# Routed expert tiles of 128 rows instead of 64, with row-major down products and the later tiles' rows read from memory

## The diff under test

Tiles have 128 slots, 8 owned and 7 spare. Two dispatches (256 slots each) form the rows of tiles 0 to 3 on the chip; the rows of tiles 4 to 14 are scattered to memory by eight indirect DMAs, read back tile by tile and transposed by TensorE. That memory is cleared in an earlier stage. Down products have the hidden rows as the stationary side and 256 columns of weights as the moving side, so their result is row-major and goes to memory after one copy. Shared down products are row-major too; the factor 1/2 of the mean moves into the hidden values. Gate weights are split in two rounded parts, and logits take one pass. Two of the shared down products stand ahead of the first dispatch, the loads of experts 6 and 7 and of the next stage's weights behind the row loads, and the last tile's down product ahead of the second shared expert.

```diff
-TILE = P // 2
-NSPARE = 15
+TILE = P
+NSPARE = 7
...
+        sp.wait_ge(self.made, 1)
+        sp.dma_start(self.rows.rearrange("(n p) d -> p n d", p=P),
+                     self.xn[:, 0, :].unsqueeze(1).broadcast_to([P, SLOTS // P, D])).then_inc(self.cleared, 16)
...
-    GROUP = 4
+    GROUP = 2
     SPAN = GROUP * TILE
+    NCHIP = 2
+    FORMED = NCHIP * GROUP
+    XROWS = 4
...
         load_expert(4)
         load_expert(5)
-        load_next(0)
-        load_next(1)
+        sp.wait_ge(px_done, NCHIP)
+        sp.wait_ge(scattered, 16 * 2 * NB)
+        for t in range(FORMED, FORMED + XROWS):
+            load_rows(t)
         sp.wait_ge(shared_down, 1)
         load_expert(6)
         load_expert(7)
+        load_next(0)
+        load_next(1)
+        for t in range(NTILES):
+            store_rows(t)
+            if t > 0 and t + FORMED + XROWS - 1 < NTILES:
+                load_rows(t + FORMED + XROWS - 1)
...
     def gpsimd(pool):
+        pool.wait_ge(slots_done, 1)
+        for n in range(2 * NB):
+            pool.indirect_dma_start(ahead.rows, bass.IndirectOffsetOnAxis(ap=slot_row[:, n:n + 1], axis=0),
+                                    ahead.xn[:, n % NB, :], None).then_inc(scattered, 16)
...
+        def row_in(t):
+            n = t - FORMED
+            act.wait_ge(row_turned, n + 1)
+            act.wait_ge(up_done, unit_of(t - FORMED) + 1)
+            act.activation(xg[t // 2 % 2][:, :, t % 2 * P:(t % 2 + 1) * P], turn_bank, ACT.Copy).then_inc(row_done, 1)
+
         def results(t):
             act.wait_ge(tile_down, t + 1)
+            if t >= 2:
+                act.wait_ge(y_stored[t % 2], 16 * (t // 2))
+            act.activation(yrow[t % 2][:], y_bank, ACT.Copy).then_inc(yrow_done, 1)
...
-        act.wait_ge(shared_down, NSH)
-        act.activation(yt[0][:], po[0][:], ACT.Copy, scale=1.0 / NSH).then_inc(yt_done, 1)
...
-                        last = pe.matmul(logit_bank[:, b * NE:(b + 1) * NE], part[:, c, s].bitcast(F32), gw[:, c, :],
+                        last = pe.matmul(mixed[:, 2 * b * NE:2 * (b + 1) * NE], part[:, c, s], ahead.gw_parts[:, c, :],
...
-            for n in range(KD):
-                d = slice(n * P, (n + 1) * P)
-                last = three_pass(pe, po[n][:], hi[:, f, d], lo[:, f, d], g_hi[e][:, f, :], g_lo[e][:, f, :],
-                                  e == 0 and f == 0, e == NSH - 1 and f == KF - 1)
+            for b in range(NB):
+                s = slice(b * P, (b + 1) * P)
+                last = three_pass(pe, sums[b], g_hi[e][:, f, s], g_lo[e][:, f, s], hi, lo,
+                                  e == 0 and f == 0 and b % 2 == 0, e == NSH - 1 and f == KF - 1 and b % 2 == 1)
...
+            for f in range(KF):
+                last = pe.matmul(y_bank, tg[t % 2][:, f, :], w[:, f, :], start=f == 0, stop=f == KF - 1)
+            last.then_inc(tile_down, 1)
+
+        def turn_row(t):
+            n = t - FORMED
+            pe.wait_ge(x_loaded[n % XROWS], 16 * (n // XROWS + 1))
+            if n > 0:
+                pe.wait_ge(row_done, n)
+            else:
+                pe.wait_ge(xg_done, NCHIP)
             for c in range(KD):
-                for f in range(KF):
-                    last = pe.matmul(y_bank[:, c, n * TILE:(n + 1) * TILE], w[:, f, c * P:(c + 1) * P], tg[n][:, f, :],
-                                     start=f == 0, stop=f == KF - 1)
-            last.then_inc(tile_down, 1)
+                last = pe.transpose(turn_bank[:, c, :], xrow[n % XROWS][:, c * P:(c + 1) * P], k.ident[:])
+            last.then_inc(row_turned, 1)
...
+        down_shared(0, 0)
+        down_shared(0, 1)
         dispatch(0)
-        for f in range(KF):
-            down_shared(0, f)
+        down_shared(0, 2)
+        down_shared(0, 3)
         turn_weights()
         for t in range(NTILES):
             up_tile(t)
             if t == 0:
                 pe.wait_ge(wt_done, 1)
-                for m in range(KD):
-                    pe.matmul(po[m][:], b3[:, m * P:(m + 1) * P], wt, start=False, stop=False)
-            if t % GROUP == 0 and t // GROUP + 1 < NGROUPS:
-                dispatch(t // GROUP + 1)
-            if t >= 3 and t % 2:
-                turn_rows((t - 3) // 2)
+                for b in range(NB):
+                    pe.matmul(sums[b], wt[:, b * P:(b + 1) * P], b3[:], start=False, stop=False)
+            if t + 1 < NCHIP:
+                dispatch(t + 1)
+            if FORMED <= t + 2 < NTILES:
+                turn_row(t + 2)
             if t > 0:
                 down_tile(t - 1)
-        up_shared(1, 0)
-        turn_rows(NPAIRS - 2)
         down_tile(NTILES - 1)
-        up_shared(1, 1)
-        turn_rows(NPAIRS - 1)
-        up_shared(1, 2)
-        up_shared(1, 3)
+        for h in range(KF):
+            up_shared(1, h)
         for f in range(KF):
             down_shared(1, f)
-        pe.wait_ge(yt_done, 2)
-        for b in range(NB):
-            for m in range(KD):
-                last = pe.transpose(back[b][:, m * P:(m + 1) * P], yt[m][:, b * P:(b + 1) * P], k.ident[:])
-            last.then_inc(back_done, 1)
```

More of the change, by code:

```diff
@@ L679, in __init__ @@
         self.gw = sb("gw", [P, KD, NE])
+        self.gw_parts = sb("gw_parts", [P, KD, 2 * NE], F32R)
         self.gb = sb("gb", [P, NE])
@@ L693, in __init__ @@
         self.spare_at = sb("spare_at", [P, NSPARE])
-        self.levels = sb("levels", [P, KF * D // P - 1])
-        self.group_at = sb("group_at", [P, -(-SLOTS // (4 * TILE))])
-        self.count_up = sb("count_up", [P, 4 * TILE])
+        self.levels = sb("levels", [P, CT // TILE - 1])
+        self.group_at = sb("group_at", [P, 2])
+        self.count_up = sb("count_up", [P, 2 * TILE])
         self.end = k.end["ca_"]
@@ L700, in __init__ @@
         self.xt_hi, self.xt_lo = late("xt_hi", [P, NB, D], F32R), late("xt_lo", [P, NB, D], F32R)
+        self.rows = k.nc.dram_tensor("moe_rows", (SLOTS, D), F32).ap()
         self.outs = k.nc.dram_tensor("moe_outs", (SLOTS, D), F32).ap()
-        self.made = sem("made")
+        self.made, self.cleared = sem("made"), sem("cleared")
+        self.gwh_done = sem("gwh_done")
         self.raw_loaded, self.small_loaded, self.zeroed = [sem(f"raw_loaded{e}") for e in range(NSH)], sem("small_loaded"), sem("zeroed")
@@ L724, in loaded @@
     def loaded(self, sp):
+        sp.wait_ge(self.cleared, 16)
         sp.wait_ge(self.small_loaded, 16 * 4)
@@ L735, in constants @@
             pool.memset(self.rank[:, e:e + 1], float(NE - e))
+        pool.memset(self.xn[:, 0, :], 0.0).then_inc(self.made, 1)
         strict = self.xn[:, NB - 1, 0:P]
@@ L769, in norm @@
         self.ln.wait(dve, b)
+        if b == 0:
+            dve.wait_ge(self.cleared, 16)
         if b == NB - 1:
-            dve.wait_ge(self.made, 4)
+            dve.wait_ge(self.made, 5)
         self.ln.apply(dve, self.xn[:, b, :], res_tile(self.k, b), b).then_inc(self.xn_done, 1)
@@ L780, in rows_high @@
     def rows_high(self, act, b, bank):
+        if b == 0:
+            act.wait_ge(self.small_loaded, 16 * 4)
+            act.activation(self.gw_parts[:, :, 0:NE], self.gw[:], ACT.Copy).then_inc(self.gwh_done, 1)
         act.wait_ge(self.xt_done, b + 1)
@@ L790, in rows_low @@
         s = slice(b * P, (b + 1) * P)
+        if b == 0:
+            dve.wait_ge(self.gwh_done, 1)
+            dve.tensor_tensor(self.gw_parts[:, :, NE:], self.gw[:], self.gw_parts[:, :, 0:NE].bitcast(F32), ALU.subtract)
         dve.wait_ge(self.xhi_done, b + 1)
@@ L823, in mixture_of_experts @@
     next_raw = [low(f"next_raw{i}", [P, KD * IN1]) for i in range(2)]
+    xrow_space = k.space(k.end["ch_"] - 2 * NB * D * 4, "cx_")
+    xrow = [xrow_space(f"xrow{i}", [P, D]) for i in range(XROWS)]
     next_raw.append(k.space(k.end["ch_"] - 2 * NB * D * 4, "cn_")("next_raw2", [P, KD * IN1]))
@@ L837, in mixture_of_experts @@
     place = top("place", [P, NB, SPAN], F32R)
-    ts = [top(f"ts{i}", [P, KF, TILE]) for i in range(2)]
-    scratch_at = k.end["cu_"]
+    ts = top("ts", [P, KF, TILE])
     tg = [top(f"tg{i}", [P, KF, TILE]) for i in range(2)]
-    ys = top("ys", [P, KD, P])
     row_at = k.end["cu_"]
@@ L844, in mixture_of_experts @@
     wt = k.space(row_at, "ct_")("wt", [P, CT])[0:EC, :]
-    lg = top("lg", [P, NB, NE])
-    eq = top("eq", [P, NB, NE])
     assert k.end["cu_"] <= 208_216, k.end["cu_"]
-    scratch = k.space(scratch_at, "cs_")
+    scratch = k.space(row_at, "cs_")
+    lg = scratch("lg", [P, NB, NE])
+    eq = scratch("eq", [P, NB, NE])
     full = scratch("full", [P, NE, ahead.levels.shape[1]])
@@ L859, in mixture_of_experts @@
     owner = scratch("owner", [P, NSPARE])
+    assert k.end["cs_"] <= k.end["cu_"], k.end["cs_"]
     g_hi, g_lo, s1, g = [], [], [], []
@@ L877, in mixture_of_experts @@
     mixed, yb = ps("mixed", [P, CT]), ps("yb", [P, CT])
-    po = [ps(f"po{i}", [P, CT]) for i in range(KD)]
-    back = [p[:, 0:D] for p in p1 + p2]
-    logit_bank = mixed[:, 0:NB * NE]
```

(165 more changed lines are left out.)

49 lines of the change are left out of this document (14 added, 35 removed).

## The program it belongs to

```python
scores = softmax(x @ gate_w + gate_b)
weights, indices = top_k(scores, 2)                   # of 8 routed experts
glu(e) = silu(x @ w1[e] + b1[e]) * (x @ w2[e] + b2[e])  # 256 -> 512
expert(e) = glu(e) @ w3[e] + b3[e]                     # 512 -> 256
out = mean(shared expert 0, shared expert 1) + sum_k weights[k] * expert(indices[k])
```

## Baseline

| what | us |
|---|---|
| time before, median of 3 runs | 504.94 (502.82 to 505.96) |
| the profiled execution's own time | 504.42 |
| its span, slowest core (core 2) | 502.7 |
| spans of cores 0 to 7 | 482.0, 484.6, 502.7, 480.6, 501.9, 479.2, 484.9, 481.3 |
| TensorE busy on core 2 | 450.1 (90%) |
| up products of the tiles, L1371 | 19% of the chain that ended last |
| down products of the tiles, L1390 | 9% of that chain |
| dispatches, L1350 | 3% of that chain |
| logits, L1303, in that chain | 6.96 |

### Its profile

The page is one execution under the profiler, slowest core; times in us unless marked ns, Lnnn a source line. Parts: engine busy times, 40 slices in busy tenths (PEclk is TensorE's granted clock), DMA queues, the critical chain, the costliest instruction groups (busy, mean ns, idle before and its releaser), DMA issues.

```text
span 502.7 us, 7879 instructions; the slowest of 8 cores (479.2 to 502.7 us)
## 1 busy us (share of the span) xinstructions
PE 450.1 (90%) x2863; PEld 391.2 (78%) x2864; DVE 300.3 (60%) x739; ACT 210.1 (42%) x446; POOL 66.1 (13%) x97
## 2 busy tenths in 40 slices
PE   3899999698999999999999993799989799999664
PEld 2667677586899999999999982577889677999432
DVE  5687864537412227444534278658786887867494
ACT  3840577434110022343334353275354463555253
POOL 5251221001100000000000026601020500000000
PEclk9999999759855589999999997699999999999888
DMA  7910880093520000000000235500010600000001
GB/s 179 286 44 0 240 264 2 11 290 117 158 95 0 12 1 22 1 23 9 15 12 12 95 110 168 168 0 0 2 43 1 251 3 0 1 1 0 0 2 42
DMA packets 10922, 33.67 MB, mean 67 GB/s; under 512 B 3514, under 2 KB 6404, under 8 KB 8708
## 3 DMA queue, kind: packets, MB, share of 16 engines
q1 hardware_dynamic: 10500, 32.13, 20.7%
q0 software_dynamic: 384, 1.05, 0.7%
HBM read 31.14 MB, written 2.03 MB: 66 GB/s over the span
## 4 chain that ended last, share of the span: by engine, by line
PE 58%; DVE 14%; issue 4%; ACT 2%; POOL 1%; POOLq 0%; DVEq 0%; ACTq 0%
PE c_p L1371 19%; PE c_yb L1390 9%; PE c_mixed L1350 3%; PE d_pj L114 2%; PE e_sc L2191 2%; PE d_pj L115 2%; PE d_pj L116 2%; PE e_po L2220 2%; PE e_pj L114 1%; PE c_mixed L1303 1%; PE e_pj L115 1%; PE e_pj L116 1%; DVE w_attn_lo L1222 1%; PE d_pkv L1787 1%; PE c_p L114 1%
## 5 line engine op out<-in xcount | busy, mean ns | idle before, releaser
L1371 PE MATMUL c_p<-cu_xg,cw_w 128*128 128x64 f32 x480 | 56.0, 275 | 0.0
L1371 PEld LDWEIGHTS c_p<-cu_xg,cw_w 128*128 128x128 f32 x480 | 54.8, 192 | 0.0
L1371 PE MATMUL c_p<-cu_xg,cr_resident 128*128 128x64 f32 x256 | 42.9, 347 | 0.0
L1190 DVE SCALAR_TENSOR_TENSOR cu_tg<-c_p,cz_b_spare,cu_ts 128x64 f32<-128x64 f32 x60 | 12.9, 278 | 50.2 <-ACT cu_ts L993 50.2
L1371 PEld LDWEIGHTS c_p<-cu_xg,cr_resident 128*128 128x128 f32 x256 | 42.4, 262 | 0.0
L965 POOL DMA_INDIRECT cy_yg<-moe_outs,cz_slot_row x8 | 10.8, 1345 | 172.9 <-DMA moe_outs<-cu_yrow 170.8
L1190 DVE SCALAR_TENSOR_TENSOR cu_tg<-c_p,ca_b,cu_ts 128x64 f32<-128x64 f32 x32 | 6.9, 278 | 44.1 <-ACT cu_ts L993 44.1
L1390 PE MATMUL c_yb<-cu_tg,cw_w 128*128 128x64 f32 x240 | 28.7, 273 | 0.0
L993 ACT ACTIVATE cu_ts<-c_p,cz_b_spare 128x64 f32<-128x64 f32 x60 | 13.9, 314 | 35.4 <-PE c_p L1371 35.4
L1390 PEld LDWEIGHTS c_yb<-cu_tg,cw_w 128*128 128x128 f32 x240 | 28.0, 192 | 0.0
L993 ACT ACTIVATE cu_ts<-c_p,ca_b 128x64 f32<-128x64 f32 x32 | 7.4, 314 | 43.3 <-PE c_p L1371 43.3
(11 more groups left out here) (428 smaller groups left out, 1147.5 us busy)
## 6 DMA issues: line engine op xcount, KB each, us to landing
cr_resident<-in_moe_w SPq DMA_DIRECT2D x8, 1536.0 KB, 12.9
ca_raw<-in_moe_w SPq DMA_DIRECT2D x2, 1536.0 KB, 16.0
cl_next_raw<-in_attn_w SPq DMA_DIRECT2D x2, 1024.0 KB, 17.4
moe_outs<-cu_yrow SPq DMA_DIRECT2D x11, 128.0 KB, 1.7
cn_next_raw<-in_attn_w SPq DMA_DIRECT2D x1, 1024.0 KB, 5.4
cm_next_raw<-in_attn_w SPq DMA_DIRECT2D x1, 1024.0 KB, 5.6
es_wall<-in_L_xattn_Wkv SPq DMA_DIRECT2D x1, 1024.0 KB, 7.4
fw_w_raw<-in_L_ffn_w_gate SPq DMA_DIRECT2D x1, 1024.0 KB, 4.8
```

The lines of the kernel that those rows point to most:

```text
L1190: last = dve.scalar_tensor_tensor(tg[t % 2][:, f, :], p2[u % 2][:, f * TILE:(f + 1) * TILE], bias, ts[t % 2][:, f, :], ALU.add, ALU.mult)
L1371: last = pe.matmul(to[u % 2][:, f * TILE:(f + 1) * TILE], w[:, n, c, f * P:(f + 1) * P], xg[t // GROUP % 2][:, c, r], start=c == 0, stop=c ...
```

## Forecast, written ahead of the run

TensorE was taken to set the pace in the routed-tile stage. From 505 us, 54 came off for the stage and smaller savings and 20 for the slowest core's clock: 431, about 430 us, range 419 to 449.

## Timing with the edit

New time over old: 0.867, so faster.

The changed kernel takes 438.39 us (median of 4 runs, 434.85 to 446.67), against 503.98 us before (502.82 to 505.96): a ratio of 0.867, 95% interval 0.860 to 0.874. The forecast was 430 us, within 419 to 449. Medians and ranges are over all runs of a kernel, while ratios and their intervals leave out the slow ones, whose cores had a lower granted clock. In seven later runs the kernel before took 498.88 us (495.66 to 504.25): how far its slowest core falls behind differs from run to run.

The account below looks back on a forecast made before the run.

Parts of the forecast that it names:

- the flat price: Tile up products on TensorE: a pass costs the same up to 128 columns, so a 128-row tile keeps its 3.57 us.
- The stage's sum: Routed tiles: 15 x 5.33 = 80 us, plus inner dispatch 2, transposes 2.5 and last wait 1 us.
- The wait for the last tile's hidden rows: End of the routed-tile stage: a short wait, put at 1 us.
- The 0.22 us for a down pass of 256 columns: Row-major down product of a tile: 8 passes at 0.22 us each, 1.76 us.
- about 50: Routed-tile stage: predicted fall of about 50 us with 15 tiles instead of 23.
- the 4 us put down for logits, filled wait and end together: Logits in one pass, shared down products ahead of the first dispatch, no transposes at the end: some 4 us saved.
- the row loads and the later expert loads fit beside TensorE: Routed-tile stage: scatter, row loads and later expert loads should fit beside TensorE's work; no time given.
- the forecast 54: Saving subtracted from 505 us: about 50 us in the tile stage plus some 4 us more.
- all of the 20 us: Slowest core's loss from some 45 us of the tile stage at half clock; most of about 20 us expected back.
- the first reason, fuller passes: Tile stage: fuller passes make half clock less likely, helping to recover most of about 20 us on the slowest core.
- Its second reason, the filled wait: Ahead of the first dispatch: shared down products fill the wait, making half clock less likely; shares the 20 us.
- The way to 510 us: Rival in the tiles: columns set a pass's price, doubling every pass, adding 80 us, about 510 us; slower given 0.02.

## Looking back

### Why the prediction was right, and where it was off

**The main cause.** A core has 15 tiles to work through instead of 23, and a tile costs nearly the same with 128 rows as with 64. The 32 passes of its up products take 3.57 us with 64 columns and 3.57 us with 128. With 15 tiles of 64 rows in the old kernel, which left out the rows of the other eight, the median of the eight cores' spans fell from 483.3 to 439.7 us: 43.6 of the 51.8 us that the whole change took off this typical core. Of the other 8.2 us, 3.7 lie ahead of the tiles on the core measured below; no run splits the rest. With 64 of 128 columns in the up products of the changed kernel, they still took 3.52 us. The forecast read this from the durations of single passes (275 ns at 64 columns, 278 at 130, 389 at 256), and it held. It took the flat price for that of a pass's weights; that is likely, but not shown, as no run changed the weights of a pass. The Trainium skill, TensorE: Matmul & The Clock Gate, section LDWEIGHTS (loading the stationary operand), puts a weight load, in ns, at its columns over 1.2, which is 107 ns for 128 columns; the trace is near it, at 112 ns from pass to pass (3.57 us over 32).

**The stage's sum.** Forecast were 5.33 us for a tile's up and down products and 0.23 for the transposes of a row tile; measured are 3.57 + 1.73 = 5.30 and 0.22. The wait for the last tile's hidden rows, put at 1 us, was 0.9. The 0.22 us for a down pass of 256 columns came with no row behind it; it measured 1.73 / 8 = 0.216. Between the same marks on core 7, which starts its logits at 99.2 us in both kernels:

| us, core 7 | before | after | after, with the next stage's weight loads behind the stores |
|---|---|---|---|
| logits begin | 99.2 | 99.2 | 99.0 |
| first up product | 129.5 | 125.8 | 125.6 |
| last up pass begins | 262.4 | 213.8 | 208.0 |
| next stage's first transpose | 294.9 | 246.2 | 240.4 |

From the first up product to the last, core 7 needs 132.9 us before and 88.0 after, 44.9 less; with the loads moved it is 82.4, or 50.5 less, where the forecast has about 50. Ahead of the tiles 3.7 us went, close to the 4 us put down for logits, filled wait and end together. Nearly all of it can be the logits, whose products end 3.4 us earlier on TensorE; the wait filled in the old kernel alone took nothing off the median of its cores (485.1 us against 483.3). The end gave nothing: 32.5 us from the last up pass to the next stage before, 32.4 after. There the chain runs through VectorE's splitting of the next stage's weights in both kernels (four pieces of 4.6 us in all before, 2.88 and 1.22 us of L1247 after), which stands ahead of the additions whether or not transposes follow.

**The step that failed: that the row loads and the later expert loads fit beside TensorE.** TensorE waits for none of these loads, but a store does. The first tile's store stood behind 5 MB of loads in one queue and landed after 17.6 us on core 7 and 14.08 on core 3, instead of 1.7; the third tile's result waited for that buffer, TensorE stood idle for 3.75 us on core 7 (1.75 us or more on six of eight cores), and on two cores the clock fell to half behind it, so that the next up products of core 7 took 4.83 us. With the two 1 MB loads of the next stage's weights put behind the stores of tiles 5 and 7, the wait was gone and the median core took 427.4 instead of 431.5 us. This more than makes up the shortfall on the typical core: 483.3 less the forecast 54 is 429.3, and 431.5 was measured. On the slowest core, which sets the time, TensorE stood idle for only 0.22 us. The Trainium skill, DMA: Bandwidth & Descriptors, section Queues, rings and completion order, says that each DMA engine takes the descriptors of a ring in their order; the 17.6 and 14.08 us behind the loads agree with it.

**The slowest core: right in kind, too hopeful in size.** The forecast gave back all of the 20 us that two cores lost by running the tiles at half clock for some 45 us. The slowest core stood 19.4 us above the median before and 6.3 after; these 6.3 us and the 2.2 on the typical core make up about the 8 us between the forecast 430 and the measured 438.39. The 20 us were read from one profiled execution, and not every one has them: in seven later runs of the kernel before, its slowest core stood 8.3 to 17.9 us above the median. What it named as the first reason, fuller passes, is borne out in one profiled execution of each kernel. No core of the changed kernel fell at the first tiles (none in the kernel with moved loads either), but seven of eight did once the up passes had 64 columns again, four of eight in the old kernel and five of eight in its form with 15 tiles. Its second reason, the filled wait, is not: with it alone in the old kernel seven of eight cores fell and one stayed at half clock to 178 us. Most of these falls were short, 3.4 us. Four cores (two of the kernel before, one of its form with 15 tiles and one of its form with the filled wait) stayed at half clock for 44.4 us, some 40 of them in narrow passes without a gap, and all four got the full clock back inside the next dispatch of 256-column passes, at 178 to 179 us. What the forecast left out is a fall elsewhere. The slowest core of the changed kernel ran from about 30 to 50 us in the first attention at half clock and started the stage 10 us late. This attention is not touched by the change, and the kernel before with the filled wait shows the same on two cores. In two of the four runs of the changed kernel, of 437.14 and 434.85 us, no core has the low mean clock that goes with it (0.928 on this one, 0.943 or more on all cores there). What makes a given core fall there in a given run stays open, and with it whether the metric can be had at 430 us each time; the lowest run with the moved loads was 430.22.

**The way to 510 us.** Columns as the price of a pass was the named rival. It would have given 7.1 us for a tile's up products; they took 3.57.

### What to carry to other kernels

Read the price of one pass at two widths before choosing a tile: where 64 and 128 columns cost the same, as here, tiles of twice the width need fewer passes at no higher price of one, even when some slots stay empty. When a change adds small transfers that something waits for, look at what stands ahead of them in their queue, not only at the bytes. With several cores and a metric of the slowest, keep the median core and the slowest apart: they moved here for different reasons, and one edit lowered the first by 3 to 4 us without showing in the second.

### What the runs showed of the hardware

TensorE can be 100% busy and stay at half clock. Core 5 of the kernel with 15 tiles of 64 rows was busy for all of 160 to 170 us at a granted clock of 0.50, in passes of 64 columns in fp32, and had the full clock back at about 178.4 us, in the passes of 256 columns of a dispatch.

The falls at the first tiles, from the granted clock in windows of 0.5 us, in one profiled execution of each kernel:

| kernel | cores that fell | back after 3.4 us | longer |
|---|---|---|---|
| before | 4 of 8 | 2 | 2, of 44.4 us |
| before, 15 tiles of 64 rows | 5 of 8 | 4 | 1, of 44.4 us |
| before, wait filled | 7 of 8 | 6 | 1, of 44.4 us |
| changed | 0 | | |
| changed, weight loads moved | 0 | | |
| changed, up products over 64 columns | 7 of 8 | 6 | 1, of 13.7 us |

All these falls came while TensorE was busy, in the short products behind the first tile's up products or in the dispatch (passes of 256 columns) that follows them. The short ones began 0.6 us ahead of that dispatch at the earliest, and the clock was back in it or within 1 us behind it. The five long ones began 0.8 to 1.0 us ahead of it, outlasted it, and ended in the next product in passes of 256 columns that the core came to, 44.4 us later in the old kernel and 13.7 in the changed one with 64 columns in its up products. Why a fall begins when it does on one core and not on another stays open.
